# First FFN of a graph network: DVE applies bias and gate weights from PSUM, ACT's relu makes the high half, and small tiles take several chunks per step

## The edit

In the first layer ACT no longer writes the hidden chunk to SBUF: DVE reads psH, adds the bias (scaled beforehand) and multiplies by the gate weights, which ACT copies once per expert from psC to an SBUF buffer cS; ACT's relu writes the high half and DVE subtracts it from the larger of the value and 0. The tiles become 2, 2, 3, 3, nine of 4, 2, 1 in the first layer and eight of 4, eight of 2, one of 1 in the second. A tile of 2 blocks takes 2 chunks in one step, a tile of 1 block takes 4 (first layer) or 2 (second), side by side in psH, hid and hsc. In the preparation ACT does all the normalising, DVE the low half in GpSimd's place, and the edge constants come later. The rows of the preparation no longer lie in the weights' buffer, and ACT issues the weight load after its fourth stage; weight magnitudes and scales come at earlier groups, and b2 has a semaphore of its own. LEAD goes from 1200 to 1700. At the end of the first layer the last results are stored before the second layer's weights are loaded. Cut to its core:

```diff
-ENDS = (([], [2, 2, 1]), ([], [2, 2, 1]))
+ENDS = (([2, 2, 3, 3], [2, 1]), ([], [2] * 8 + [1]))
...
 XR = 7
-XA = 4
-LEAD = 1200
+LEAD = 1700
 HS = 3
+HB = 3
+AHEAD = 2
+WLOAD = 3
...
-        wbuf = sb("wbuf", [P, (2 * NX + 1) * SLOT[0]])
+        wbuf = sb("wbuf", [P, (2 * NX + AHEAD) * SLOT[0]])
         wbuf_h = wbuf[:, :].bitcast(F16)
-        x0 = wbuf[:, 0:sh.NROW * D].rearrange("p (j d) -> p j d", d=D)
+        work = sb("work", [P, sh.NROW * D])
+        x0 = work[:, :].rearrange("p (j d) -> p j d", d=D)
...
+                self.CH = [min(self.HC, SUB // b) for b in self.BT]
+                self.MT = [self.M // c for c in self.CH]
+                self.MB = [sum(self.MT[:t]) for t in range(self.NT + 1)]
...
-                self.at_reduce = 10
+                self.at_mags = ((0, 0, 0, 1), (2, 3, 4, 5))[i]
+                self.at_scales = (4, 8)[i]
+                self.at_b2 = (7, 11)[i]
+                self.at_reduce = (3, 10)[i]
...
 
 
                 def step(x):
-                    return self.TT[x] + 64
-
-                late = [(step(t - 1), self.M * (t - 1) + n) for n in range(self.at_take)]
+                    return self.CH[x] * self.TT[x] + 64
+
+                late = [(step(t - 1), self.K(t - 1, n)) for n in range(self.places(t - 1).take // self.CH[t - 1])]
                 if t == 1:
                     return [(LEAD, k) for k in range(4)] + late
-                return [(step(t - 2), self.M * (t - 2) + n) for n in range(self.turn, self.M)] + late
+                turn = -(-(18, 1)[self.i] // self.CH[t - 2])
+                return [(step(t - 2), self.K(t - 2, n)) for n in range(turn, self.MT[t - 2])] + late
...
+            def places(self, t):
+
+                r = self.CH[t]
+                if self.i == 0:
+                    back, result, dev, normed, feat, copied, project, projected, tokens, squared = (
+                        (4, 5, 6, 7, 8, 9, 12, 13, 16, 17) if r == 4 else
+                        (r, r + 1, 4, 4, 6, 7, 9, 10, 11, 12))
+                    take, bias, lin, norm, gate, comb = 13, 12, 18, 22, 24, 29
+                    return Places(take, bias, lin, norm, gate, comb, back, result, dev, normed, feat, copied,
+                                  project, projected, tokens, squared)
+                take, bias, lin, norm, gate, comb = (1, 2, 3, 7, 9, 13) if r == 1 else (2, 3, 5, 8, 10, 14)
+                return Places(take, bias, lin, norm, gate, comb, r, r + 1)
+
+            def parts_of(self, t, n):
+
+                r = self.CH[t]
+                return range(n * r, (n + 1) * r)
 
             def at(self, t, n):
...
             for l, results in ((L[0], results0), (L[1], results1)):
                 if l.i == 1:
...
@@ -545,11 +599,11 @@
                         results(t - 1)
                     if l.i == 0 and not last:
                         seed_load(l, t + 1)
-                if l.i == 0:
-                    sp.wait_ge(l.hid_used, l.M * l.NT)
+                results(l.NT - 1)
+                if l.i == 0:
+                    sp.wait_ge(l.hid_used, l.MB[l.NT])
                     sp.dma_start(L[1].raw(0, NX), a["w1_1"]).then_inc(L[1].w1_loaded, 16)
                     sp.dma_start(L[1].raw(NX, NX), a["w2_1"]).then_inc(L[1].w2_loaded, 16)
-                results(l.NT - 1)
...
-            for i in range(NX7):
-                pool.wait_ge(s_t0h, i + 1)
-                pool.tensor_tensor(stg[i % 2][:, :, D:2 * D], x0[:, i * XR:(i + 1) * XR, :],
-                                   stg[i % 2][:, :, 0:D], ALU.subtract).then_inc(s_t0l, 1)
-            pool.wait_ge(s_edge, 64)
+            pool.wait_ge(s_edge, 32)
             pool.wait_ge(s_flag, 1)
...
             def up(l, t, n):
 
-                e, c, x = n // l.HC, n % l.HC, xnT[t % 2]
-                wait(pe, l.hid_active, l.M * t + n - 1)
-                for k in range(KD):
-                    for m, (i, j) in enumerate(PARTS):
-                        last = mm(psH[n % 2][:, 0:l.TT[t]], l.w1(e, i, k, c), x[:, j, k, 0:l.TT[t]],
-                                  start=(k == 0 and m == 0), stop=(k == KD - 1 and m == 2))
+                x, w, g = xnT[t % 2], l.TT[t], l.K(t, n)
+                wait(pe, (l.hid_scaled, l.hid_active)[l.i], g - 1)
+                for q, v in enumerate(l.parts_of(t, n)):
+                    e, c = v // l.HC, v % l.HC
+                    for k in range(KD):
+                        for m, (i, j) in enumerate(PARTS):
+                            last = mm(psH[g % 2][:, q * w:(q + 1) * w], l.w1(e, i, k, c), x[:, j, k, 0:w],
+                                      start=(k == 0 and m == 0), stop=(k == KD - 1 and m == 2))
                 last.then_inc(l.hid_summed, 1)
...
-                wait(pe, l.hid_scaled, l.M * t + l.HC * e)
+                if l.i == 0:
+                    wait(pe, l.spread_copied, NX * t + e)
+                else:
+                    wait(pe, l.hid_scaled, l.K(t, e * l.HC // l.CH[t]))
                 mm(psC[:, 0:l.TT[t]], spread[:, e, :], cT[t % 2][:, 0:l.TT[t]], start=True, stop=True)\
...
-                pe.wait_ge(l.hid_lo, l.M * t + n + 1)
-                for d in range(KD):
-                    for m, (i, j) in enumerate(PARTS):
...
+                for q, v in enumerate(l.parts_of(t, n)):
+                    e, c = v // l.HC, v % l.HC
+                    for d in range(KD):
+                        for m, (i, j) in enumerate(PARTS):
+                            if (q, d, m) == (0, 0, 1) and more and r == 1 and s + 2 == l.M:
+                                pe.wait_ge(l.comb_ready, at[0] + 2)
+                            if (q, d, m) == (0, 0, 1) and taking:
+                                pe.wait_ge(l.out_ready, l.CB[at[0]])
+                            if (q, d, m) == (0, 1, 0) and gs:
+                                pe.wait_ge(l.onehot_ready, gs[-1] + 1)
+                            if (q, d, m) == (0, 1, 2) and gs:
+                                pe.wait_ge(l.window_added, gs[0])
+                            last = mm(psY[d][:, 0:w], l.w2(e, i, c, d), h[:, j, q * w:(q + 1) * w],
+                                      start=False, stop=(v == l.M - 1 and m == 2))
                 last.then_inc(l.hid_used, 1)
...
-            def t0_normed(i):
+            def t0_factors(i):
                 dve.wait_ge(s_t0s, i + 1)
                 v = slice(i * XR, (i + 1) * XR)
                 link(dve.reciprocal(t0rs[:, v], t0sd[:, v]))
-                for j in range(i * XR, i * XR + XA):
-                    last = ts_(t0nb[:, j:j + 1], t0mv[:, j, 0:1], t0rs[:, j:j + 1], -1.0, ALU.mult, ALU.mult)
-                last.then_inc(s_t0r, 1)
-                for j in range(i * XR + XA, (i + 1) * XR):
-                    last = ts_(x0[:, j, :], x0[:, j, :], t0mv[:, j, 0:1], t0rs[:, j:j + 1],
-                               ALU.subtract, ALU.mult)
-                last.then_inc(s_t0n, 1)
+                dve.scalar_tensor_tensor(t0nb[:, v], t0mv[:, v, 0], -1.0, t0rs[:, v],
+                                         ALU.mult, ALU.mult).then_inc(s_t0r, 1)
+
+            def t0_low(i):
+                dve.wait_ge(s_t0h, i + 1)
+                tt_(stg[i % 2][:, :, D:2 * D], x0[:, i * XR:(i + 1) * XR, :], stg[i % 2][:, :, 0:D],
+                    ALU.subtract).then_inc(s_t0l, 1)
+
...
+                if l.i == 0:
+                    b1 = l.b1[:, :, :].rearrange("p e c -> p (e c)")
+                    link(ts_(b1, b1, l.s_w1, XS, ALU.mult, ALU.mult))
...
-                link(ts_(inv, inv, l.s_h, None, ALU.mult))
+                if l.i == 0:
+                    link(ts_(inv, inv, l.s_h, l.un_up, ALU.mult, ALU.mult))
+                else:
+                    link(ts_(inv, inv, l.s_h, None, ALU.mult))
                 link(tt_(rb, cb, rep(inv, 2, NX), ALU.mult))
...
@@ -1280,18 +1368,34 @@
 
             def scale(l, t, n):
 
-                dve.wait_ge(l.hid_active, l.M * t + n + 1)
-                if n % l.HC == 0:
-                    dve.wait_ge(l.spread_ready, NX * t + n // l.HC + 1)
-                h = hid[n % 4][:, 0:l.TT[t]]
-                tt_(h, h, psC[:, 0:l.TT[t]], ALU.mult).then_inc(l.hid_scaled, 1)
+                r, w, k = l.CH[t], l.TT[t], l.K(t, n)
+                dve.wait_ge((l.hid_summed, l.hid_active)[l.i], k + 1)
+                if n * r % l.HC == 0 and l.i == 1:
+                    dve.wait_ge(l.spread_ready, NX * t + n * r // l.HC + 1)
+                if l.i == 0:
+                    if n * r % l.HC == 0:
+                        dve.wait_ge(l.spread_copied, NX * t + n * r // l.HC + 1)
+                    wait(dve, l.hid_lo, k - HB + 1)
+                    for q, v in enumerate(l.parts_of(t, n)):
+                        e, c, o = v // l.HC, v % l.HC, slice(q * w, (q + 1) * w)
+                        last = dve.scalar_tensor_tensor(hid[k % HB][:, o], psH[k % 2][:, o], l.b1[:, e, c:c + 1],
+                                                        cS[e % 2][:, 0:w], ALU.add, ALU.mult)
```

(118 more changed lines are left out.)

356 lines of the change are left out of this document (191 added, 165 removed).

## The computation

```python
x = x + _L0_gnn_ref(_layernorm(x), edge_weight1, W, b, src, dst)        # mean of gathered neighbours, linear
x = x + _L0_ffn_ref(_layernorm(x)[None], Wg, bg, bias, W1, b1, W2, b2)[0]
#   combine = softmax of the top 2 of x @ Wg + bg + bias
#   h = relu(x @ W1[e] + b1[e]); y = h @ W2[e] + b2[e]; out = sum_e combine_e * y_e   (256 -> 512 -> 256)
x = x + _L1_gnn_ref(_layernorm(x), edge_weight, Wp, bp, W1, b1, W2, b2, src, dst)
#   h = relu(x @ Wp.T + bp); agg = sqrt(segment_sum(w * h[src] ** 2)); h @ W1.T + b1 + agg @ W2.T + b2
x = x + _L1_ffn_ref(_layernorm(x)[None], router_w, w1, b1, w2, b2)[0]
#   tokens + sum_e combine_e * (gelu(x @ w1[e] + b1[e]) @ w2[e] + b2[e])              (256 -> 256 -> 256)
```

## The kernel as it stood

| what | before |
|---|---|
| time, median of 3 | 2762.78 us (2758.75 to 2764.26) |
| profiled execution, its own time | 2761.22 us |
| span of the profile | 2759.2 us |
| mean granted clock of TensorE | 0.939 |
| PE busy | 2284.4 us, 83% |
| DVE busy | 1806.2 us, 65% |
| ACT busy | 1134.0 us, 41% |
| POOL busy | 1689.4 us, 61% |
| chain that ended last | PE 42%, POOL 29%, DVE 13%, issue 12% |

### Profiler output for the unedited kernel

The page is one execution under the profiler, slowest core; times in us unless marked ns, Lnnn a source line. Parts: engine busy times, 40 slices in busy tenths (PEclk is TensorE's granted clock), DMA queues, the critical chain, the costliest instruction groups (busy, mean ns, idle before and its releaser), DMA issues.

```text
span 2759.2 us, 44303 instructions
## 1 busy us (share of the span) xinstructions
PE 2284.4 (83%) x16325; PEld 1379.2 (50%) x16325; DVE 1806.2 (65%) x4532; ACT 1134.0 (41%) x1835; POOL 1689.4 (61%) x1678
## 2 busy tenths in 40 slices
PE   0137999999999999999999644688877888878997
PEld 0134555555555555555468534444444454445566
DVE  8576777777777777777767543356555555556665
ACT  4023444444444444444556511243433333333466
POOL 3677657566575575664330077777777777777730
PEclk9998999999999999999999855699999999999999
DMA  5633333333333333332220212222222222222210
GB/s 207 252 107 109 106 102 108 96 112 98 96 114 89 103 107 95 106 105 73 72 62 17 92 51 62 53 63 70 70 70 59 63 70 70 63 59 70 65 51 11
DMA packets 115778, 237.82 MB, mean 86 GB/s; under 512 B 30290, under 2 KB 69452, under 8 KB 115044
## 3 DMA queue, kind: packets, MB, share of 16 engines
q0 software_dynamic: 66560, 163.68, 21.2%
q1 hardware_dynamic: 48996, 71.26, 7.5%
HBM read 209.16 MB, written 25.67 MB: 85 GB/s over the span
## 4 chain that ended last, share of the span: by engine, by line
PE 42%; POOL 29%; DVE 13%; issue 12%; DMA 2%; ACT 2%; DVEq 0%; POOLq 0%; SPq 0%; ACTq 0%
POOL ring L593 28%; PE psH L686 15%; PE psY L717 15%; PE psM L781 4%; DVE hsc L1293 2%; DVE hid L1287 2%; PE psE L668 2%; DMA ring<-table,src_s 1%; PE psM L733 1%; PE psC L693 1%; PE psM L741 1%; PE psE L670 1%; PE psE L676 1%; ACT hid L1476 1%; DVE ohbuf L1093 1%
## 5 line engine op out<-in xcount | busy, mean ns | idle before, releaser
L593 POOL DMA_INDIRECT ring<-table,src_s x1664 | 1659.8, 997 | 913.3 <-issue 642.4
L686 PE MATMUL psH<-xnT,wbuf 128*128 128x512 f16 (+2 forms) x4032 | 901.3, 361 | 1.9 <-ACT hid L1476 1.7
L717 PE MATMUL psY<-hsc,wbuf 128*128 128x512 f16 (+2 forms) x4032 | 888.9, 356 | 12.3 <-DVE acc L1126 7.9
L1476 ACT ACTIVATE hid<-psH,b,scl 128x512 f32<-128x512 f32 (+2 forms) x672 | 486.3, 724 | 917.7 <-PE psH L686 915.4
L1287 DVE TENSOR_TENSOR hid<-hid,psC 128x512 f32<-128x512 f32 (+2 forms) x672 | 416.3, 619 | 473.8 <-ACT hid L1476 296.6
L717 PEld LDWEIGHTS psY<-hsc,wbuf 128*128 128x128 f16 x4032 | 387.2, 99 | 420.1 <-DVE acc L1126 23.3
L686 PEld LDWEIGHTS psH<-xnT,wbuf 128*128 128x128 f16 x4032 | 378.2, 102 | 311.6 <-issue 26.8
L676 PE MATMUL psE<-ohbuf,ring 128*128 128x40 f32 x1664 | 254.2, 307 | 215.9 <-DMA ring<-table,src_s 215.9
L1293 DVE TENSOR_TENSOR hsc<-hid,hsc 128x512 f16<-128x512 f32 (+2 forms) x672 | 416.1, 619 | 0.3 <-ACT hsc L1484 0.3
L1484 ACT ACTIVATE hsc<-hid 128x512 f16<-128x512 f32 (+2 forms) x672 | 380.7, 566 | 15.5 <-DVE hid L1287 15.1
L676 PEld LDWEIGHTS psE<-ohbuf,ring 128*128 128x128 f32 x1664 | 239.8, 218 | 273.9 <-DMA ring<-table,src_s 266.5
(11 more groups left out here) (161 smaller groups left out, 1827.5 us busy)
## 6 DMA issues: line engine op xcount, KB each, us to landing
ring<-table,src_s POOLq DMA_INDIRECT x1664, 2.5
wbuf<-w_in SPq DMA_DIRECT2D x2, 4096.0 KB, 20.8
wbuf<-x_in SPq DMA_DIRECT2D x7, 896.0 KB, 12.2
table<-ring SPq DMA_DIRECT2D x7, 896.0 KB, 3.6
feat<-table SPq DMA_DIRECT2D x11, 512.0 KB
xin<-x_in SPq DMA_DIRECT2D x11, 512.0 KB
x_d<-x SPq DMA_DIRECT2D x11, 512.0 KB, 3.2
xin<-x_d SPq DMA_DIRECT2D x11, 512.0 KB
```

The source lines that it names most:

```text
L593: pool.indirect_dma_start(out=l.ring[:, g % l.R, k, :], out_offset=None, in_=l.table, in_offset=bass.IndirectOffsetOnAxis(ap=src_s[:, c:c ...
L686: last = mm(psH[n % 2][:, 0:l.TT[t]], l.w1(e, i, k, c), x[:, j, k, 0:l.TT[t]], start=(k == 0 and m == 0), stop=(k == KD - 1 and m == 2))
L717: last = mm(psY[d][:, 0:l.TT[t]], l.w2(e, i, c, d), h[:, j, 0:l.TT[t]], start=False, stop=(n == l.M - 1 and m == 2))
L1476: f(hid[n % 4][:, 0:l.TT[t]], psH[n % 2][:, 0:l.TT[t]], (ACT.Relu, ACT.Gelu)[l.i], scale=l.un_up, bias=l.b1[:, n // l.HC, n % l.HC:n % l.H ...
```

## Forecast, written ahead of the run

Start limited by preparation and gathers, first layer by TensorE, second by gathering plus a tail; -54 (first FFN) - 5 (stores) - 30 (tail) + 5 (fixed work) = -84, more if TensorE loses less early: 2670 us, range 2625 to 2715.

## Timing with the edit

New time over old: 1.0039, so close to no change.

| | before | changed |
|---|---|---|
| time, median of 11 runs each | 2761.92 us (2757.46 to 2764.26) | 2771.14 us (2765.45 to 2776.30) |
| span of the profile | 2759.2 us | 2771.7 us |

The ratio is 1.0039 (95% interval 1.0029 to 1.0050): 9 us slower.

A forecast was written before the change was run, and what follows sets the result against it.

The forecast's parts named there:

- an earlier first FFN: At the start: fewer groups ahead and a shorter preparation, less a GpSimd wait, bring the first FFN about 54 us earlier.
- earlier stores: Between the layers: storing the last results ahead of the second layer's weights saves perhaps 5 us.
- a shorter tail behind the last gather: End of second layer: 2-block tiles leave less FFN after the last gather; 30 of 105 us go.
- the small tiles' fixed work: In the small tiles: their fixed work costs some 5 us in all.
- the activation: First layer: moving it from ACT to DVE is worth nearly nothing, as PE has no idle time to give back.
- the gathers at their old rate: Second layer: the gather rate stays, 1.3 us per indirect DMA, 1080 us for 832.
- the strongest way to the other side: Small tiles: normalising and gating outlast a 2-block tile's FFN, 8 us or more lost each, 2770 us; slower given 0.05.
- DVE's share, 307 of 400 us: First layer: DVE, busy 307 of 400 us, has room for an operand from PSUM.
- The preparation: Before the gathers: GpSimd's 3.9 us subtractions go to DVE, which loses its share of normalising; an estimated 14 us saved.
- the earlier magnitudes: At the start: GpSimd waits for the weight magnitudes after 3 groups, costing some 5 us.
- 45 us for 17: Before the first FFN: 17 groups instead of 26; 9 groups of 4 gathers at about 1.25 us save 45 us.

## Looking back

### Why the prediction was wrong

I predicted 2670 us, faster; the kernel became 9 us slower. The main cause of the measured outcome is that the small tiles take two inner chunks per FFN step. With one chunk per step in the second layer alone the kernel took 2722.2 us instead of 2771.1, and with one chunk in both layers 2708.75. So with one chunk, the same tiles, activation and preparation are 2.0% faster than the kernel before, and the double steps cost 62 us.

My sum was 54 us for an earlier first FFN, 5 for earlier stores and 30 for a shorter tail behind the last gather, less 5 for the small tiles' fixed work. The term that failed most is that last one, the fixed work of small tiles (residual, normalising, gating), put at 5 us without a row to show it. It took away most of the early start, and in the second layer, packed into double steps, it turned the gain of 30 us into a tail 13 us longer. The second is the activation, put at nothing, which costs 14 us.

**How the double step costs.** A step of two chunks of 256 columns streams as many columns as one of 512, so it looks free. But in the second layer the fixed work of the neighbouring tiles is then spread over 8 steps, not 16. PE may not go on before DVE has added the last edge group's sums to its accumulator, and this window addition stands in DVE's queue behind whatever fixed work comes first. In one double step DVE went 6.6 us from one window addition (2555.2) to the next (2561.8), with the residual, the layer norm and an ACT root and table load between, while PE stood 2.7 us for it. From 2400 to 2640 us PE waited 34.3 us so, and 0.6 with one chunk per step; a 2-block tile took 47.6 and 39.2 us. The Trainium skill, page "TensorE: Matmul & The Clock Gate", section "Architectural detail: the array is 16× 32×32, not 1× 128×128", says that ACT and DVE are strict FIFO; the trace agrees in the stop above, where the sums were ready at 2557.35 and the addition began at 2561.80, behind DVE's other work. The run with one chunk also moved the fixed work to other chunks of the tile, so what the width alone costs and what the places cost was not separated. Nor is a wide step always bad: in the first layer's last tile, which has no next tile's work to carry, four chunks per step were 7 us faster than one (31.9 and 38.7 us up to the second layer's first gather, steps and places together).

**PE's clock.** Behind that 2.73 us stop seven products of 256 columns took 1.67 us, about 0.24 each, where twelve took 1.47 ahead of it; the mean granted clock was 0.99 from 2553 to 2562 us and 0.59 from 2562 to 2570. From 2400 to 2640 us it was 0.86, a mixture of 2.4 and 1.2 GHz, and 0.96 with one chunk per step. Five 2-block tiles with 1509 products took 238.0 us with double steps and 195.9 without. Of these 42 us, 25 are PE's busy time (197.4 and 172.6 us for the same products) and 17 its idle time (40.6 and 23.3). So more than half of the loss is not in the stops but in products that ran at the lower clock.

**"Tiles of 2 blocks leave less FFN behind the last gather: 30 us."** The mechanism was right and the size nearly so, but not in the kernel as changed. With one chunk per step the tail was 80.2 us, 25 less than the 105.1 of before; with two it was 118.0. I had also kept the gathers at their old rate. They took 1088.6 us from the first to the last, with one chunk 1075.9 and before 1075.7; from 2400 to 2656 us GpSimd waited 10.8 us for ring places that a late PE hadn't emptied, with one chunk 1.5. I had named the strongest way to the other side: a chain of normalising and gating too long for a 2-block tile, eight such tiles and four early ones losing 8 us or more each, at 2770 us. In the second layer this is what happened (8.4 us a tile), and I gave it a chance of one in twenty. But the chain does fit in a 2-block tile at one chunk per step. In the first layer the double steps cost the two early 2-block tiles 5.0 and 0.4 us, and the activation adds its 14, so that 2770 came so near to 2771.1 is luck. The double step stood in the diff, and the forecast gave it no price.

**"Moving the activation to DVE is worth nearly nothing."** It costs 14 us: with ACT's activation back the kernel took 2756.9 us. I took DVE's share, 307 of 400 us, for room. But DVE's product, which now reads psH and adds the bias, takes 746 ns instead of 686, and where gating and window additions fall into the same step of a full tile, PE waits 0.8 us for it. A full tile went from 109.5 to 110.4 us. With ACT's activation the second layer's gathers begin 17 us earlier (1547.8 instead of 1565.0), from 3 us at the start, 5 in the four small first tiles, 6 in the seven full tiles after them and 4 behind those; 14 of them reach the end. In the small first tiles it is not the window additions that PE waits less for (17.0 and 16.0 us), but psH, which DVE's product frees (3.6 us in the change). Whether the longer product or the later release costs there was not separated.

**"The first FFN 54 us earlier."** It was 50.6 us earlier (174.9 instead of 225.5), and the lead was 48.4 us at the first tile. The failing step was to count this as time gained. In the stage that follows, PE is the limit, and what the start leaves out or the small tiles add is done there. Ten blocks took 314.7 us, before 279.0, and 12.7 us of the lead were left. The groups that were no longer summed ahead of the FFN are the smaller part: a group costs PE 0.6 us (80 products fewer, those of 4 groups, made a full tile 2.3 us shorter, 107.2 instead of 109.5), and these ten blocks held 53 groups instead of some 44, so about 5 us. The other 30 are the fixed work of four tiles where two and a half stood, the double steps and PE's waits: over these ten blocks PE was busy 290.4 us instead of 270.9 and idle 24.3 instead of 8.1. Still, these tiles are worth it: with the old tiles in the first layer the kernel took 2801.2 us, 30 more. A part of that is the late start of 240 us that the new preparation and LEAD give a 4-block tile, so the 30 us are not all gained on the kernel before.

**Smaller terms.** The preparation gave 5.9 us, not 14 (first gather at 75.4 instead of 81.3). GpSimd waited 9.35 us for the earlier magnitudes, but it had stood 5.93 us at the same place before, so that they cost 3.4, not 5. From the first gather to the first FFN product it is 99.5 us instead of 144.1, so that 16 groups instead of 26 gave about what I said (45 us for 17). The stores ahead of the weight load did too: from the issue of the last table store to the first gather 3.6 us instead of 8.7.

### What to carry to other kernels

When an in-order engine carries both the inner loop and the next tile's fixed work, a batched step can double what lies between two of its signals even if the total stays the same: look at the longest stretch between the signals that another engine waits for, not at the busy share. Batch the steps of a tile that carries no such work: here that paid. An earlier start of a stage limited by one engine is worth only what is left after the work that it pushes onto that engine, and smaller tiles push their fixed work there too. When a diff changes tile sizes and steps together, price and test the two apart: here one gained and the other lost more.

### What the runs showed of the hardware

- Products of 256 columns are as cheap per column as those of 512: in the change twelve took 1.47 us (at 2557.30) and six of 512 took 1.46 (at 700.00), with new weights for each and the granted clock at 0.99 and 1.00.
- Stops of at most 2.8 us, 21 of them from 2400 to 2640 us, went with a mean granted clock of 0.86 in the change. With one chunk per step, where these stops were gone but others of up to 3.5 us stood, it was 0.96.
- A table load on ACT took 1.28 us and the next activation began 0.01 us behind it. The Trainium skill, page "ScalarE: Activation LUTs", section "What ACT_TABLE_LOAD costs", gives about 1283 ns for the load, which the trace agrees with, and about 1380 ns of drain with it. Here the root ended at 2558.17 and the next activation began at 2559.48, which leaves no room for that drain; the measurement decides.
- The low half of a stage of 7 blocks took 2026 ns on DVE and 3884 ns on GpSimd.
